# Attention with the column scores ten slots behind, and a new order of the matmuls in each half slot

### What is the reference?

```
q, k, v = split(h @ W_qkv + b_qkv)                  # 16 heads, 18 wide, 1024 positions
scores  = einsum('bhqd,bhkd->bhqk', q, k) * 18**-0.5
attn    = softmax(scores, axis=-1)
o       = einsum('bhqk,bhkd->bhqd', attn, v)
x       = x + gate * (o @ W_proj + b_proj)
```

### Which lines change?

The lag of the column scores falls from `TB + 3` = 11 to `TB + 2` = 10 slots. Within a slot each half now runs row scores, projection products, two column scores (head 0 and head 1 of one half of the queries), and half of the weighing. Before, the first half ran two column scores, row scores, products and weighing, and the second half one column score, row scores with the heads swapped, products, one column score and weighing. The transpose of the maxima, last in its slot before, stands ahead of the second half of the weighing. The projection's products are spread over ten slots instead of eleven, and the last copy of their results comes at slot 10 instead of 11.

```diff
-                LAG = 3
+                LAG = 2
                 BEHIND = TB + LAG
                 WEIGH_LAG = 2
                 SLOTS = ROWS + BEHIND + WEIGH_LAG
...
-                    COPY_AT = {3: 0, 6: 1, 8: 2, 11: 3}
+                    COPY_AT = {3: 0, 6: 1, 8: 2, 10: 3}
 
                 def project(pe, s, half):
 
                     n = 2 * s + half
-                    for u in range(3 * n // 2, min(UNITS, 3 * (n + 1) // 2)):
+                    for u in range(5 * n // 3, min(UNITS, 5 * (n + 1) // 3)):
                         proj.product(pe, u)
...
                         for s in range(SLOTS):
                             c, v = s - BEHIND, s - BEHIND - WEIGH_LAG
-                            if 0 <= c < ROWS:
-                                score(pe, c, 0)
-                                score(pe, c, 1)
                             if s < ROWS:
                                 rows(pe, s, 0, 0)
                             if b > 0:
                                 project(pe, s, 0)
+                            if 0 <= c < ROWS:
+                                score(pe, c, 0)
+                                score(pe, c, 1)
                             if 0 <= v < ROWS:
                                 weigh(pe, v, 0)
-                            if 0 <= c < ROWS:
-                                score(pe, c, 2)
                             if s < ROWS:
-                                rows(pe, s, 1, 1)
+                                rows(pe, s, 1, 0)
                             if b > 0:
                                 project(pe, s, 1)
                             if 0 <= c < ROWS:
+                                score(pe, c, 2)
                                 score(pe, c, 3)
+                            if turned_pair(s) is not None:
+                                turn_maxima(pe, turned_pair(s))
                             if 0 <= v < ROWS:
                                 weigh(pe, v, 1)
-                            if turned_pair(s) is not None:
-                                turn_maxima(pe, turned_pair(s))
```

### What does the profiler show before the change?

The page is one execution under the profiler, slowest core; times in us unless marked ns, Lnnn a source line. Parts: engine busy times, 40 slices in busy tenths (PEclk is TensorE's granted clock), DMA queues, the critical chain, the costliest instruction groups (busy, mean ns, idle before and its releaser), DMA issues. The chain is left out here.

```text
span 2949.7 us, 50911 instructions
## 1 busy us (share of the span) xinstructions
PE 2558.3 (87%) x18996; PEld 1719.3 (58%) x18996; DVE 1977.5 (67%) x3749; ACT 1314.9 (45%) x2694; POOL 380.3 (13%) x836
## 2 busy tenths in 40 slices
PE   6888779989986987998998498989895898899688
PEld 3467653355335965335433398989895333633388
DVE  1567669938957546984895655454557895789564
ACT  1000047865873123786587321111114587478521
POOL 0556400012001000001100100000001001200200
PEclk9778788999997998999999699999998799999889
DMA  4200000000010000000001011010000000000100
GB/s 144 56 1 1 1 9 6 17 9 2 14 39 19 0 20 7 8 15 8 2 16 37 19 41 41 1 41 0 1 0 27 2 17 13 1 6 17 49 1 32
DMA packets 46449, 54.40 MB, mean 18 GB/s; under 512 B 22057, under 2 KB 36539, under 8 KB 45968
## 3 DMA queue, kind: packets, MB, share of 16 engines
q1 hardware_dynamic: 46258, 51.83, 6.2%
HBM read 47.93 MB, written 2.70 MB: 17 GB/s over the span
## 5 line engine op out<-in xcount | busy, mean ns | idle before, releaser
L1368 DVE TENSOR_REDUCE mx<-row_ps 128x2 f32<-128x1024 f32 x768 | 918.6, 1221 | 85.5 <-PE row_ps L1261 81.1
L1349 ACT ACTIVATE pr<-cps 128x512 f32<-128x512 f32 x1536 | 824.1, 601 | 153.7 <-PE cps L1282 131.6
L1282 PE MATMUL cps<-qs,ks 56*128 56x512 f32 x1536 | 504.9, 486 | 9.1 <-ACT pr L1349 2.9
L1296 PE MATMUL o_ps<-pr,val 128*32 128x256 f32 (+1 forms) x5760 | 484.8, 412 | 0.0
L1261 PE MATMUL row_ps<-ks,qs 54*128 54x512 f32 x1536 | 454.9, 476 | 30.3 <-DVE mx L1368 22.9
L1282 PEld LDWEIGHTS cps<-qs,ks 56*128 56x128 f32 x1536 | 209.8, 189 | 344.8 <-ACT pr L1349 272.9
L1596 ACT ACTIVATE oT<-up 128x512 f32<-128x512 f32 (+1 forms) x240 | 133.1, 555 | 555.9 <-PE up L850 544.1
L848 PE MATMUL up<-hh,w1h 128*128 (+1 forms) x864 | 250.1, 289 | 66.1 <-DVE w L774 66.1
L1296 PEld LDWEIGHTS o_ps<-pr,val 128*32 128x32 f32 x5760 | 116.5, 108 | 245.5 <-issue 155.7
L1619 PE MATMUL dn<-w2h,gh 128*128 128x288 f32 x864 | 255.4, 296 | 0.0
L1620 PE MATMUL dn<-w2l,gh 128*128 128x288 f32 x864 | 255.0, 295 | 0.0
(11 more groups left out here) (268 smaller groups left out, 3709.6 us busy)
## 6 DMA issues: line engine op xcount, KB each, us to landing
inv_b<-inv_d SPq DMA_DIRECT2D x168, 64.0 KB, 2.0
w2r<-in_fc_w SPq DMA_DIRECT2D x6, 1296.0 KB
w1r<-in_fc_w SPq DMA_DIRECT2D x12, 576.0 KB
wa<-in_ada_w SPq DMA_DIRECT2D x6, 864.0 KB
wv<-in_rot_W SPq DMA_DIRECT2D x3, 1536.0 KB
sums<-o_sb SPq DMA_DIRECT2D x168, 2.0 KB, 1.8
wqr<-in_qkv_w SPq DMA_DIRECT2D x6, 432.0 KB
w1r<-in_fc_w SPq DMA_DIRECT2D x18, 144.0 KB
```

What stands on the lines that cost most here:

```text
L1282: pe.matmul(col_ps[n % 3][:, :], ks[r:r + KA, p, kt * P:kt * P + P], qs[r:r + KA, p, qh * 512:qh * 512 + 512], start=True, stop=True).then ...
L1296: mm = pe.matmul(o_ps[32 * j:32 * j + 32, cols], val[:, kt, 2 * p + j % 2, :], pr[:, c % 3, j, cols], start=kt == 0, stop=part == 1 and kt ...
L1349: act.activation(pr[:, c % 3, e, :], col_ps[n % 3][:, :], ACT.Exp).then_inc(col_free.sem, 1)
L1368: dve.tensor_reduce(mx[:, p % 2, :, t, half], row_ps[half][:, :, :], AX_X, ALU.max).then_inc(rowmax.sem, 1)
```

### What were the times without the change?

| what | value |
|---|---|
| median of 3 runs | 2961.86 us (2953.2 to 2962.03) |
| the profiled execution | 2951.46 us, span 2949.7 us |
| TensorE matmul busy | 2558.3 us (87%) |
| TensorE weight load busy | 1719.3 us (58%) |
| VectorE busy | 1977.5 us (67%) |
| ScalarE busy | 1314.9 us (45%) |
| GpSimd busy | 380.3 us (13%) |
| mean granted TensorE clock | 0.904 |

### What happened to the run time?

New time over old: 1.0045, so close to no change.

The changed kernel takes 2972.19 us (median of 6 runs, 2965.34 to 2975.65) against 2956.22 us (6 runs of the kernel before, 2948.55 to 2962.03). The ratio is 1.0045, 95% interval 1.0027 to 1.0063: about 13 us slower, where about 11 us faster than the 2961.9 us then known had been forecast. The profiled execution took 2965.34 us, with a span of 2963.6 us.

A forecast was written before the change was run, and what follows sets the result against it. The prediction took VectorE and TensorE, nearly level in the attention phases, as the bound. Its terms, -12.6 (lag), -10 (order) and +12 (late maxima), made about -11 us from 2961.9: 2951 us, range 2930 to 2975.

The forecast's parts named there:

- the limit: Six attention phases of 64 row slots: VectorE and TensorE nearly level; VectorE's reductions 918.6 us in all, 85.5 us waiting before them.
- The worth of a drain slot: Drain of each phase: one slot is 2.23 us, read from the exponentials' starts at 606.70 and 608.93.
- the order as a gain: Transpose of the maxima: with row scores leading, half of VectorE's 0.44 us idle, 0.2 us, goes in 48 pairs: 10 us off.
- 12.6 us for the drain slots: Lag of ten slots instead of eleven: one drain slot fewer in each of six phases, 6 x 2.1 = 12.6 us off.
- late maxima: Maxima needed a slot sooner, 1.9 to 2.3 us after the copy: a 0.25 us stall in 48 pairs gives back 12 us.
- 2.5 us had been estimated: Transfers of the maxima: they were to land about 2.5 us after the end of the copy.
- The 0.14 us by which a slot of row scores alone was to grow: With the shorter lag, a slot that had only row scores becomes a full one, at about 0.14 us more.
- The way to slower that the prediction named: Maxima 0.7 us late in each of 48 pairs, order gaining nothing: +21 us, 2983 us; slower had chance 0.21.

### Why was the prediction wrong?

The measured outcome, 0.45% slower, has two main causes, and both are waits of TensorE that its own order hands on to VectorE's row maxima. With one slot less of lag, the maxima of each pair land after TensorE asks for them; with row scores first in each half slot, nothing is left to fill the time in which a column score waits for ScalarE. A pair of heads went from 20.60 to 21.23 us. The order alone makes it 20.86 us, the lag alone in the old order 21.02 us. The measured time lies inside the stated range of 2930 to 2975 us only because that was wide: the forecast was 11 us faster, and the kernel is 13 us slower.

**What was right.** The prediction named the limit, VectorE and TensorE nearly level in each slot, and it holds: the reductions take 1.22 us each before and after, and the time moved with the gaps in front of them and with the drains. The worth of a drain slot, 2.23 us, was measured again at 2.24 us.

**The step that failed: the order as a gain.** The prediction said that row scores first in the half slot keep a late exponential from holding up the reductions, and booked 10 us as a gain, by way of the transpose of the maxima. There the gap did shrink, from 0.44 to 0.36 us, but the next reduction now waits 0.08 us instead of 0.01: together 0.45 us a pair before and after, no gain. And a wait on an engine that takes its instructions in the program's order only moves: whatever stands behind the waiting instruction pays. In the slot in which ScalarE copies a finished pair's output, the old order had row scores between the third and the fourth column score, and they filled the wait for the first exponential. The new order has run them already, TensorE idles 0.32 us before the fourth score, and the weighing of 1.06 us and the next row scores come behind it: the gap there grew from 0.47 to 0.72 us. With the new order and the old lag the kernel took 2966.29 us, ratio 1.0025 [1.0016, 1.0035], about 7 us slower where 10 us faster had been booked. Its trace has 0.26 us more in a pair, 8 us over the 30 later pairs (the last five steps of each of the six phases), and 0.37 us more in each drain, 2 us, whose cause was not looked for. With ScalarE's copy cut from 0.60 to 0.23 us in five of eight pairs, which leaves out most of their output, the gap fell to 0.53 us and the changed kernel to a ratio of 1.0019; so the copy is part of the cause. The page TensorE: Matmul & The Clock Gate of the Trainium skill (section "Architectural detail: the array is 16× 32×32, not 1× 128×128") says that ScalarE's queue is strictly first in, first out. This trace agrees: the copy of 0.60 us begins at 558.82, and the slot's exponentials start behind it, at 559.30, 0.64 us after their first column score (558.66). With the short copy it was 0.49 us.

**The term that was mis-sized: the lag.** The prediction booked 12.6 us for the drain slots and allowed 12 us, 0.25 us in 48 pairs, for late maxima. In the changed kernel 2.72 us passed from the end of ScalarE's copy to the first score, where 2.5 us had been estimated, and VectorE's gap is 0.36 us in the mean of 36 pairs. The difference between the new order with ten slots (21.23 us a pair) and with eleven (20.86 us) is 0.37 us, 11 us over the 30 later pairs: in sum about what was allowed, by a larger wait in fewer pairs. What was left out is the last pair of each phase, whose maxima hold TensorE for 0.74 to 0.79 us in the drain. That and the order's 0.37 us are most of what is missing: of the 2.24 us of a drain slot only 1.04 us arrived, 6 us in six phases instead of 12.6. The 0.14 us by which a slot of row scores alone was to grow is also too little: it was read from the mean slot (2.61 us) and an undisturbed one (2.47 us), while in the kernel before the slots of row scores alone take 2.27 us (row scores at 446.22, 447.36 and 448.49, half a slot apart), 0.2 us less than a full one.

By these traces order and lag add up. The order costs 8 us in the pairs and 2 us in the drains; the lag costs 11 us in the pairs, and its drains, 1.41 us shorter than with the order alone, return 8 us. That is some 13 us, as measured.

With the lag alone changed, in the old order, the kernel took 2971.26 us, ratio 1.0044 [1.0026, 1.0061], and its column scores waited 24.7 us for these transfers. The gap is 0.43 us there and 0.36 us in the new order, which fits the row scores that stand ahead of the first column score in it. That the lag alone cost as much as both (1.0044 and 1.0045) is within the intervals, but its pairs and drains account for only some 5 of its 13 us. In its profile the first two steps from pair to pair of each phase took 262.4 us in sum against 256.2 us in the changed kernel; in the run with the short copy, which does the same as the changed kernel up to there, they took 261.1 us. So these steps vary by 5 us for no change, and the rest of the lag's cost is not placed.

The way to slower that the prediction named, maxima 0.7 us late in each pair and an order that gains nothing (21 us slower), came true in part: 0.36 us late, and no gain at the transpose. The order's own cost at the copy was in neither account.

Of the 2.72 us from copy to score, the issues of the two transfers take 1.39 us on SyncE's queue, and about 2.0 us pass from the start of the second to the score. The page DMA: Bandwidth & Descriptors (section "Anatomy of one DMA — SWDGE (gpsimd) path") gives about 2.0 us as the fixed cost of a transfer from GpSimd, most of it at its completion. These transfers are issued from SyncE and not from GpSimd, and no run here parts their 2.0 us; the size is the same.

**What stays open.** The rest of the gap at the copy, 0.53 us with the shorter copy against 0.47 us in the kernel before, was not taken apart; ScalarE's copy holds it no longer, since ScalarE then idles 0.10 us before the first exponential. A maxima transfer in one issue instead of two was not tried, so how far a quicker transfer alone would repair the lag of ten slots is not shown.

### What carries over to other kernels?

When a lag is shortened, take the chain from the producer's end to the consumer's start (copy, issue, landing) from the trace and subtract the time at which the consumer would come unhindered; here a miss of 0.36 us in each of six pairs of a phase and of 0.78 us in its drain, 2.9 us, costs more than the slot of 2.24 us that is saved once. When instructions of an in-order engine are reordered, ask for each wait which instruction stood in its shadow: moving useful work ahead of a wait leaves the wait bare. And look at the irregular slots (first tile of a group, transposes, copies) one by one, since in the regular slots here old and new order ran at the same 2.47 us.

### What did the runs show of the hardware that was not expected?

At the same granted clock of 1.00, the two orders of the regular slot take the same time: six reductions in 7.41 to 7.42 us in both, although the old order runs the heads' score matmuls in alternation with row scores and the new one in pairs of a kind. The pairing was worth nothing here, for or against. But VectorE's reductions leave no idle time in these slots, so whether TensorE's own part of the slot changed is not shown.

While slots hold only row scores in the first phase, TensorE's granted clock stood at 0.50, the lower of its two levels, and it came back only some ten microseconds after column scores had joined in the changed kernel (0.84 in the stretch 456 to 458 us; the first column score starts at 445.96). In the kernel before, column scores join at 449.08, and the clock is 0.50 up to 458 and 0.69 in the stretch 458 to 460 us. The lines, from the changed kernel, give the stretch, its length, TensorE's busy time and matmuls in it, the granted clock, and what the DMA engines did.

```profile
444.00:446.00 2.00, 1.59 (x6) 0.50 0.04 12
456.00:458.00 2.00, 2.00 (x22) 0.84 0.00 0
458.00:460.00 2.00, 2.00 (x20) 1.00 0.00 0
```

The start of a phase is uneven from phase to phase in both kernels (the first two steps from pair to pair sum to 40.5 to 44.5 us in the changed one), but over the six phases these steps came to 256.7 us in the profile before and 256.2 us in the one after, and so bear no part of the difference between these two.
